# A feed-forward stage on one core: norms applied two steps behind their statistics, and the first of them by two wide operations

## What was changed

Every norm of the stage is applied two steps after its statistics instead of one (`NORM_LAG`), so all lags behind that point grow: lin1 and hT 2 to 3, lin2 4 to 5, w 5 to 6, wn and wg 6 to 8, res 7 to 9, o 8 to 11, the store 9 to 12; zg 1 to 2. xb on POOL moves from lag 0 to lag 4. The number of steps that each engine walks grows with the lags.

The norm of y is applied on DVE by two operations over all four rows (512 elements a partition): zs is y times rstd, z is zs plus shift, with rstd and shift broadcast along the 128 features. zs stands after y in DVE's order, z where it stood, after the statistics of res and of w. y gets four buffers for two; zs is a new tile with two.

```diff
-    jb, ub, k = back(j, u, 1)
+    jb, ub, k = back(j, u, NORM_LAG)
     act.wait_ge(n.ready, k + 1)
...
-        y, z = sb("n1_y", [P, 2, T, D]), sb("n1_z", [P, S, T, D])
+        y, z, zs = sb("n1_y", [P, S, T, D]), sb("n1_z", [P, S, T, D]), sb("n1_zs", [P, 2, T, D])
...
# SP
-                    jb, ub, gb = back(j, u, 9)
+                    jb, ub, gb = back(j, u, 12)
...
# PE: transposes 2 to 3, lin2 4 to 5, lin1 2 to 3
-                    jb, ub, gb = back(j, u, 4)
+                    jb, ub, gb = back(j, u, 5)
...
# ACT: wn 6 to 8, hT and gelu 2 to 3, o 8 to 11
-                    jb, ub, gb = back(j, u, 6)
+                    jb, ub, gb = back(j, u, 8)
...
# DVE: res 7 to 9, w 5 to 6
                         dve.wait_ge(rows_in[u], (j + 1) * 48)
-                        dve.tensor_tensor(y[0:p, u % 2, 0:t], skips[0:p, u, 0:t], ags[0:p, u, 0:t], ALU.add)\
+                        r, s = turn_of(j, u)
+                        if late(r):
+                            dve.wait_ge(zs_ready, g - S + 1)
+                        dve.tensor_tensor(y[0:p, s, 0:t], skips[0:p, u, 0:t], ags[0:p, u, 0:t], ALU.add)\
                            .then_inc(y_ready, 1)
+                    ja, ua, ga = back(j, u, 2)
+                    if works(ga, NG):
+                        pa, ta = geometry(ga)
+                        dve.wait_ge(norms.ready, ga + 1)
+                        if not isinstance(ga, int) or ga >= 2:
+                            dve.wait_ge(z_ready, ga - 1)
+                        dve.tensor_tensor(zs[0:pa, ua % 2, 0:ta], y[0:pa, ua % S, 0:ta],
+                                          norms.rstd[0:pa, ua, 0, 0:ta].unsqueeze(2).to_broadcast([pa, ta, D]),
+                                          ALU.mult).then_inc(zs_ready, 1)
...
-                    ja, ua, ga = back(j, u, 1)
...
-                        dve.wait_ge(norms.ready, ga + 1)
-                        for c in range(ta):
-                            last = dve.tensor_scalar(z[0:pa, s, c, :], y[0:pa, ua % 2, c, :],
-                                                     norms.rstd[0:pa, ua, 0, c:c + 1],
-                                                     norms.shift[0:pa, ua, 0, c:c + 1], ALU.mult, ALU.add)
-                        last.then_inc(z_ready, 1)
+                        dve.wait_ge(zs_ready, ga + 1)
+                        dve.tensor_tensor(z[0:pa, s, 0:ta], zs[0:pa, ua % 2, 0:ta],
+                                          norms.shift[0:pa, ua, 0, 0:ta].unsqueeze(2).to_broadcast([pa, ta, D]),
+                                          ALU.add).then_inc(z_ready, 1)
...
# POOL: xb 0 to 4, wg 6 to 8, zg 1 to 2
-                    g = j * U + u
-                    if works(g, NG):
+                    jb, ub, gb = back(j, u, 4)
+                    if works(gb, NG):
```

More of the change, by code:

```diff
@@ L47 @@
 AHEAD = 2
+NORM_LAG = 2
 LN_EPS = 1e-5
@@ L1555, in nodes1 @@
         y_ready, z_ready, zT_p_ready = sem("n1_y_ready"), sem("n1_z_ready"), sem("n1_zT_p_ready")
+        zs_ready = sem("n1_zs_ready")
         hT_ready, lin1_ready, gelu_ready = sem("n1_hT_ready"), sem("n1_lin1_ready"), sem("n1_gelu_ready")
@@ L1581, in body @@
                         sp.dma_start(group(out, gb), o[0:p, ub % S, 0:t]).then_inc(stored[ub % S], 16)
-                walk(sp, NG, 9, body)
+                walk(sp, NG, 12, body)
                 for s in range(S):
@@ L1589, in body @@
                 def body(j, u):
-                    jb, ub, gb = back(j, u, 2)
+                    jb, ub, gb = back(j, u, 3)
                     if works(gb, NG):
@@ L1620, in body @@
                                       start=True, stop=True).then_inc(lin1_ready, 1)
-                walk(pe, NG, 4, body)
+                walk(pe, NG, 5, body)
             @block.scalar
@@ L1640, in body @@
                                        scale=g1_col[:]).then_inc(hT_ready, 1)
-                    jo, uo, go = back(j, u, 8)
+                    jo, uo, go = back(j, u, 11)
                     if works(go, NG):
@@ L1654, in body @@
                                            bias=bf1_col[:, f:f + 1]).then_inc(gelu_ready, 1)
-                walk(act, NG, 8, body)
+                walk(act, NG, 11, body)
             @block.vector
@@ L1666, in body @@
                     g = j * U + u
-                    jc, uc, gc = back(j, u, 7)
+                    jc, uc, gc = back(j, u, 9)
                     if works(gc, NG):
@@ L1676, in body @@
                            .then_inc(r_ready, 1)
-                    jb, ub, gb = back(j, u, 5)
+                    jb, ub, gb = back(j, u, 6)
                     if works(gb, NG):
@@ L1703, in body @@
                             dve.wait_ge(zg_ready, ga - S + 1)
-                        dve.wait_ge(norms.ready, ga + 1)
-                        for c in range(ta):
-                            last = dve.tensor_scalar(z[0:pa, s, c, :], y[0:pa, ua % 2, c, :],
-                                                     norms.rstd[0:pa, ua, 0, c:c + 1],
-                                                     norms.shift[0:pa, ua, 0, c:c + 1], ALU.mult, ALU.add)
-                        last.then_inc(z_ready, 1)
+                        dve.wait_ge(zs_ready, ga + 1)
+                        dve.tensor_tensor(z[0:pa, s, 0:ta], zs[0:pa, ua % 2, 0:ta],
+                                          norms.shift[0:pa, ua, 0, 0:ta].unsqueeze(2).to_broadcast([pa, ta, D]),
+                                          ALU.add).then_inc(z_ready, 1)
                     if works(g, NG):
                         dve.wait_ge(y_ready, g + 1)
-                        norms_stat(dve, norms, 0, y[:, u % 2], p, t, u)
+                        norms_stat(dve, norms, 0, y[:, u % S], p, t, u)
                     if isinstance(g, int):
-                        norms_spread(dve, norms, u, g, sum(max(0, min(k + 1, NG)) for k in (g, g - 5, g - 7)))
+                        norms_spread(dve, norms, u, g, sum(max(0, min(k + 1, NG)) for k in (g, g - 6, g - 9)))
                     else:
-                        norms_spread(dve, norms, u, g, 3 * g + 3 - 5 - 7)
-                walk(dve, NG, 7, body)
+                        norms_spread(dve, norms, u, g, 3 * g + 3 - 6 - 9)
+                walk(dve, NG, 9, body)
             @block.gpsimd
@@ L1723, in body @@
                 def body(j, u):
-                    g = j * U + u
-                    if works(g, NG):
[L1726 to L1730, removed]
+                    jb, ub, gb = back(j, u, 4)
+                    if works(gb, NG):
+                        p, t = geometry(gb)
+                        if late(jb):
+                            pool.wait_ge(r_ready, gb - U + 1)
+                        pool.wait_ge(rows_in[ub], (jb + 1) * 48)
+                        pool.tensor_tensor(xb[0:p, ub, 0:t], xs[0:p, ub, 0:t], b2n_row[0:p, 0:t], ALU.add)\
                             .then_inc(xb_ready, 1)
-                    jb, ub, gb = back(j, u, 6)
+                    jb, ub, gb = back(j, u, 8)
                     if works(gb, NG):
@@ L1739, in body @@
                                            ALU.mult).then_inc(wg_ready, 1)
-                    jb, ub, gb = back(j, u, 1)
+                    jb, ub, gb = back(j, u, 2)
                     if works(gb, NG):
@@ L1749, in body @@
                     norms_root(pool, norms, u, j * U + u, half, root_d)
-                walk(pool, NG, 7, body)
+                walk(pool, NG, 9, body)
 _INS = ['x', 'src', 'dst', 'edge_attr_64', 'L0_gnn_W1', 'L0_gnn_gamma', 'L0_gnn_beta', 'L0_gnn_W2', 'L0_gnn_b2',
```

## What the kernel has to compute

```python
h = _ln(conv + x, g1, b1)
ffn = jax.nn.gelu(h @ Wf1 + bf1, approximate=False) @ Wf2 + bf2
return _ln(ffn + h, g2, b2)
...
x = _layernorm(x + _L1_gnn_ref(...), axis=-1)
```

## The kernel as it stood

| | us |
|---|---|
| median of 3 runs (5108.89 to 5113.44) | 5112.65 |
| the profiled execution, its own time | 5113.25 |
| its span, first to last instruction | 5111.5 |
| feed-forward stage, from its first transfer's end to the end of the span | about 1,680 |
| busy over the span: PE, DVE, ACT, POOL | 4034.4, 2839.0, 2247.7, 3905.9 |

### Profiler output for the unedited kernel

How to read it: one execution, slowest core, us unless ns; L and a number is a source line. 1 busy time by engine, 2 the same in 40 slices (tenths; PEclk the granted TensorE clock), 3 DMA queues, 4 the chain that set the end, 5 groups by cost and what they waited for, 6 DMA issues and landing times. The chain is left out here.

```text
span 5111.5 us, 87563 instructions
## 1 busy us (share of the span) xinstructions
PE 4034.4 (79%) x24439; PEld 3123.3 (61%) x24439; DVE 2839.0 (56%) x8159; ACT 2247.7 (44%) x4505; POOL 3905.9 (76%) x4561
## 2 busy tenths in 40 slices
PE   1432222666999979888898898949999999999998
PEld 1432221555666668778787788836666666666665
DVE  2110000344999933333333333339999999999997
ACT  0100000000888833222222222217777777777777
POOL 2777777760999977777777777748888888888887
PEclk9665555898999989999989989969999999999999
DMA  7611111898888844443444434422333333333332
GB/s 257 247 49 45 45 45 57 295 327 270 279 286 287 287 130 132 125 122 121 121 121 122 121 121 124 125 90 87 127 127 124 123 123 123 126 128 123 123 123 89
DMA packets 453518, 753.75 MB, mean 147 GB/s; under 512 B 127146, under 2 KB 140552, under 8 KB 453420
## 3 DMA queue, kind: packets, MB, share of 16 engines
q1 hardware_dynamic: 355902, 571.88, 33.7%
q0 software_dynamic: 63168, 117.46, 8.1%
q10 hardware_dynamic: 34350, 63.23, 3.3%
HBM read 504.72 MB, written 259.46 MB: 150 GB/s over the span
## 5 line engine op out<-in xcount | busy, mean ns | idle before, releaser
L1619 PE MATMUL n_lin_p<-n_hT,Wf_s 128*128 128x512 f32 x1568 | 723.8, 605 | 41.4 <-ACT n_hT L1639 40.4
L1608 PE MATMUL n_lin_p<-Wf_s,n_act_T 128*128 128x128 f32 x6256 | 750.5, 279 | 0.0
L1608 PEld LDWEIGHTS n_lin_p<-Wf_s,n_act_T 128*128 128x128 f32 x6256 | 713.1, 192 | 44.3 <-issue 44.2
L821 POOL TENSOR_TENSOR n_norms_root<-n_norms_spread,half 128x12 f32<-128x12 f32 x203 | 532.7, 2624 | 102.3 <-DVE n_norms_spread L811 102.3
L665 PE MATMUL l_total<-l_rows,l_same 128*128 128x128 f32 x784 | 185.4, 412 | 515.1 <-issue 500.6
L1706 DVE TENSOR_SCALAR n_z<-n_y,n_norms_rstd,n_norms_shift 128x128 f32<-128x128 f32 (+1 forms) x782 | 554.0, 767 | 50.3 <-POOL n_norms_shift L827 50.1
L1653 ACT ACTIVATE n_act_T<-n_lin_p,bf_col 128x512 f32<-128x512 f32 (+1 forms) x784 | 533.6, 682 | 88.7 <-PE n_lin_p L1619 82.0
L449 POOL DMA_INDIRECT l_rows<-in_x,idx_cols x392 | 399.7, 1020 | 200.4 <-issue 200.4
L449 POOL DMA_INDIRECT e_xs<-x,e_idx x392 | 403.1, 1028 | 125.2 <-issue 117.3
L1619 PEld LDWEIGHTS n_lin_p<-n_hT,Wf_s 128*128 128x128 f32 x1568 | 283.1, 191 | 352.8 <-issue 303.2
L665 PEld LDWEIGHTS l_total<-l_rows,l_same 128*128 128x128 f32 x784 | 161.0, 305 | 549.7 <-issue 547.9
(11 more groups left out here) (234 smaller groups left out, 9812.0 us busy)
## 6 DMA issues: line engine op xcount, KB each, us to landing
n_agg<-agg SPq DMA_DIRECT2D x390, 256.0 KB, 3.5
l_x<-in_x SPq DMA_DIRECT2D x195, 256.0 KB, 4.1
l_agg<-agg SPq DMA_DIRECT2D x195, 256.0 KB, 4.0
n_x<-in_x SPq DMA_DIRECT2D x195, 256.0 KB
x<-n_o ACTq DMA_DIRECT2D x195, 256.0 KB
e_x_rows<-x SPq DMA_DIRECT2D x195, 256.0 KB
skipped<-e_skip SPq DMA_DIRECT2D x195, 256.0 KB, 3.4
n_x<-x SPq DMA_DIRECT2D x195, 256.0 KB, 2.7
```

The source lines that it names most:

```text
L821: pool.tensor_tensor(n.root[:, u], n.spread[:, u], by_kind(half), ALU.pow).then_inc(n.root_ready, 1)
L1608: mm = pe.matmul(lin2_p[0:p, ub % 2, c * D:(c + 1) * D], act_T[:, ub % 2, f, c * p:(c + 1) * p], Wf2_s[:, f, :], start=False, stop=(c == t ...
L1619: pe.matmul(lin1_p[:, f, 0:t * p], Wf1_s[:, f * D:(f + 1) * D], hT[:, ub % 2, 0:t * p], start=True, stop=True).then_inc(lin1_ready, 1)
```

## On the chip

Faster: a run takes 1.6% less time than it did.

| | before | after |
|---|---|---|
| median, us (6 runs each) | 5112.78 (5108.89 to 5121.37) | 5029.81 (5028.43 to 5038.24) |
| profiled execution, its own time | 5113.25 | 5029.95 |
| its span | 5111.5 | 5028.0 |
| first matmul of the first group | 3444.28 | 3443.24 |
| first matmul of the last group | 5080.23 | 4994.91 |

The ratio after to before is 0.9841, with a 95% interval of 0.9829 to 0.9854: 83 us less, where 80 were forecast. The spans account for it. The 195 steps between the first matmuls of the first and the last group give 195 x (8.389 - 7.957) = 84.3. The first comes 1.0 sooner; from the last to the end of the span it is 33.1 for 31.3, 1.8 more. Together 83.5, which is 5111.5 - 5028.0.

The account below looks back on a forecast made before the run. POOL's ring was taken to bound the kernel at 8.39 us a step, PE next at 7.95; with the jump 7.98, so 195 x (8.39 - 7.98) = 80 us off 5113.25 gives 5033, range 5022 to 5100.

Parts of the forecast that it names:

- The bound: Feed-forward stage: POOL bounds the kernel before at 8.38 us a step; PE becomes the bound after, at 7.95.
- The ring: POOL's repeating root, xb, wg, zg with waits between: forecast to fall from 8.38 to 7.87 us a step.
- Lag 2: z, wn and o use an older root, so waits on shift go, with POOL's 0.53 us for wn.
- The wide operations and the hold: Wide z enters as xb ends, finishes 0.55 us later and holds wg, which ends 1.12 us after z.
- z at 1.3 held from 4.07: DVE's z, ready 4.07 us after spread starts, is held by xb until 5.42, so shows 1.3 us.
- The new tie: DVE's w waits until ACT has read w of two groups before; fits with 0.15 to 1.3 us to spare.
- The loop jump: DVE loses 0.45 us at the jump once in eight steps; 0.025 us a step added, giving 7.98.
- Fill and drain: Stage's ends: first z some 2 us sooner, +4 at the end; net put at 0, between -5 and +5 us.
- z missing the boundary: Rival: z does not get in between xb and wg; 8.27 to 8.33 us a step, 5090 to 5101 us; chance 0.18.
- another wait in the place of the old one: Rival: wg still waits for ACT's late wn, so 0.53 us stays; no change, 5113 us; chance 0.10.
- DVE late through the tie: Rival: w's wait pushes zs into xb; DVE's step is 8.55 us, 5144 us in all; chance 0.07.
- The fourth: Rival: POOL's hold moves to res, y or spread, so DVE's longer own work counts; 5152 us; chance 0.03.

Follow-up runs that it names:

- the lag alone: Kernel after, but with the four narrow z operations of before in z's place: 5081.67 us, ratio 0.9934 to the kernel before.
- the run without the bias: Kernel after with the bias matmul ahead of lin2 left out: 5023.96 us, ratio 0.9822 to the kernel before.
- z early: Kernel after without the bias matmul, with zs ahead of y and z behind y, before the statistics: 4987.30 us, ratio 0.9741 to the kernel before.

## Review

### Why the prediction came out as it did

*The bound.* For the kernel before it held: taking 0.41 off PE changed nothing. For the kernel after, PE has the pace and the full queue that were forecast, but it is not alone. The ring is under it in plain steps only, 7.88 or 7.89; with the jump it comes to 7.96 as well, and 0.41 less on PE made the steady step no shorter.

*Lag 2.* The 0.53 before wg went, as said; alone it is worth 33 us of span, which the prediction had not priced apart.

*The wide operations and the hold.* z ended 0.55 after xb and wg 1.13 after z, for 0.55 and 1.12 forecast; the gap operation got in between wg and zg, and its square was held 1.22 by zg. The ring came to 7.89 for 7.87 in a plain step. The main uncertainty, whether z gets in at the boundary, went as taken: the lag alone shows both sides, since the operation that waited got in and the next one was held by wg.

*Root's 2.68* was counted as POOL's own. Where res starts behind root, at the jump, root takes 2.27 (4562.53, res at 4562.90). Where res starts just ahead of it, root ends 2.82 after the start of res: 4554.46 to 4557.28 after, 4605.53 to 4608.35 before. So some 0.41 of the ring, before as after, goes with res ahead of root, as if res held it. This did no harm to the sum, as it stands on both sides; a res placed elsewhere was not tried.

*z at 1.3 held from 4.07* was too long: its groups in the kernel after (busy, mean ns, idle before) show 1.09, because w waits for wn in many steps and z is issued later into the same xb. Without that wait (four buffers of w) it is 1.29.

```profile
L1718 DVE TENSOR_TENSOR n_z<-n_zs,n_norms_shift 128x512 f32<-128x512 f32 x196 | 213.4, 1089 | 0.1
...
L1702 DVE TENSOR_TENSOR n_zs<-n_y,n_norms_rstd 128x512 f32<-128x512 f32 x196 | 137.9, 704 | 1.2 <-POOL n_norms_shift L828 1.1
...
L1686 DVE TENSOR_TENSOR n_w<-n_lin_p,n_zg 128x512 f32<-128x512 f32 x196 | 135.0, 689 | 49.8 <-ACT n_wn L836 43.2 <-PE n_lin_p L1610 3.3
```

*The new tie* is there, 0.4 at the longest between 3700 and 4900, and costs nothing.

*The loop jump* was mis-sized: 0.025 a step was put in, 5 us in all, and PE pays none: the step across the jump is 7.96 like the others. For the ring I had put 0.45 in eight steps; by the run without the bias it loses 0.43 across the jump and 0.06 in each of the three steps behind it, some 0.6. Its slack against PE, 0.07 or 0.08 a step, is about 0.6 in eight, too: just enough, and that the two are equal is luck. With 7.957 in the sum, it gives 84 and not 80.

*Fill and drain* were put at 0 and are +0.8: the first matmul comes 1.0 sooner, not 2, and the end costs 1.8. The first of these is no clean reading: the first agg came 0.59 later than in the trace of before, and the first matmul stands between 3442.5 and 3448.0 in the runs with lag 2.

*The rivals.* z missing the boundary, another wait in the place of the old one, and DVE late through the tie: none shows in the rows above. The fourth, that the hold moves instead of going, does not show here either. The wide operations with lag 1, where zs has no stretch beside root to run in, come near its 5152 with 5149.02, but by another way: its price was DVE's own longer work, and there it is POOL that waits longer for z. The Trainium skill's rule that I weighed there (VectorE: DVE Perf Modes, "Why `tensor_tensor` can't do 2×_2P or 4×") agrees in direction: four narrow operations beside root take 1.11, two wide ones one behind the other 1.28 (0.60 from start to start and 0.68). A doubled rate is not shown by this, as a narrow one does both steps at once. But with lag 2 DVE has time to spare, so the slower form costs nothing.

### What to carry to other kernels

Where two engines exclude each other, count the waiting operations and not only their lengths: here one got in at each boundary of the other engine's queue, so one wide operation passed where two of four narrow ones were held. Look for a stretch in which the other engine does not hold (here root), and move the work there; the lag that frees it from its inputs is what makes the move possible. And before adding up gains on one ring, find the next one: here PE stood 0.43 under the old ring. Where two bounds have come to the same pace, as PE and the new ring have, taking one away gains nothing and only taking away both shortens the step; and a ring is to be counted with its loop's jump.

### What the runs showed of the hardware

*The exclusion* works on narrow one-input operations too: in the lag-alone kernel two of the four that take 0.33 free are stretched to 1.29 and 1.30. It does not take in all of DVE: four of the statistics, which read one tensor, take 0.85 inside xb (4558.15) and 0.86 inside wg (4559.75), as elsewhere. A rule of the Trainium skill (SBUF — State Buffer, "SBUF: two separate sides") states it as an exclusive lock: of a DVE operation with two SBUF inputs, or in a two-port mode, and a GpSimd one, the first has the shared ports for its whole instruction. The rows of xb, wg and z agree. Those of root do not: root takes 2.68 from 4554.60 and reads SBUF, and y and zs, both with two SBUF inputs, take 0.68 each, as when free, y wholly inside root and zs but for its last 0.16. Root did not hold them, whatever its time goes into; the measurement decides here, and the whole change rests on it. The other way round it may be held: 2.27, or 2.68 with res just ahead.

*The bias matmul*, 512 columns of bf16 with three rows, costs PE 0.41 between fp32 matmuls in both places tried, nearly as much as one fp32 matmul of lin1 at 0.43. Why was not tried further.

*The jump of the loop* costs DVE 0.45 and POOL 0.31, and PE nothing that shows. What it costs a ring of both is read from the ring: 0.43 and three times 0.06 without the bias, and 8.38 for 7.65 with z early.
